# Attention scores as one fp32 matmul of 64 rows per head and query tile, in place of stacked high and low parts

**Profiler page.** The page is one execution under the profiler, slowest core; times in us unless marked ns, Lnnn a source line. Parts: engine busy times, 40 slices in busy tenths (PEclk is TensorE's granted clock), DMA queues, the critical chain, the costliest instruction groups (busy, mean ns, idle before and its releaser), DMA issues.

```text
span 640.2 us, 13375 instructions
## 1 busy us (share of the span) xinstructions
PE 582.7 (91%) x3352; PEld 421.5 (66%) x3353; DVE 460.6 (72%) x986; ACT 355.7 (56%) x832; POOL 287.6 (45%) x502
## 2 busy tenths in 40 slices
PE   3938899999999999999999999999999989999940
PEld 2826567767777776766777777676677557777730
DVE  6675977777878888787778887778778636666615
ACT  2444566666666666666666666666666533333411
POOL 3121444545445454455544445454554505555532
PEclk9967999999999999999999999999999989999975
DMA  6995356655566666655556666666558512112114
GB/s 230 181 236 136 83 150 152 168 135 139 135 149 154 153 154 154 160 153 135 139 135 152 153 155 154 154 154 156 135 139 201 190 42 54 55 54 54 42 59 162
DMA packets 62096, 88.03 MB, mean 138 GB/s; under 512 B 9488, under 2 KB 26768, under 8 KB 61952
## 3 DMA queue, kind: packets, MB, share of 16 engines
q1 hardware_dynamic: 59808, 83.15, 51.8%
q0 software_dynamic: 2272, 4.69, 2.3%
HBM read 12.30 MB, written 8.40 MB: 32 GB/s over the span
## 4 chain that ended last, share of the span: by engine, by line
PE 79%; DVE 6%; DMA 4%; SPq 4%; issue 3%; ACT 1%; POOL 1%; DVEq 0%; POOLq 0%; ACTq 0%
PE bank L1007 17%; PE score L981 10%; PE score L982 9%; PE bank L995 8%; PE extra L995 8%; PE score L1110 6%; PE bank L1017 4%; PE bank L969 4%; SPq L298 2%; PE bank L921 2%; PE bank L923 2%; PE bank L922 2%; PE extra L1127 2%; PE bank L1117 2%; DMA tokens_t<-tokens_t 1%
## 5 line engine op out<-in xcount | busy, mean ns | idle before, releaser
L395 POOL TENSOR_SCALAR probs<-probs,inv_sum 128x512 f32<-128x512 f32 x256 | 174.0, 691 | 239.3 <-DVE inv_sum L751 237.7
L511 ACT ACTIVATE probs<-score,exp_bias 128x512 f32<-128x512 f32 x256 | 173.4, 683 | 49.9 <-DVE exp_bias L745 49.8
L743 DVE TENSOR_REDUCE row_max<-score 128x2 f32<-128x1024 f32 x128 | 156.6, 1223 | 49.4 <-PE score L982 49.2
L521 ACT ACTIVATE late<-bank 128x512 f32<-128x512 f32 x128 | 76.3, 596 | 87.7 <-PE bank L995 87.6
L1007 PE MATMUL bank<-late,v_unit 128*64 128x512 f32 x512 | 123.8, 605 | 0.0
L981 PE MATMUL score<-k_hi_stack,q_stack 128*128 128x512 f32 x256 | 114.8, 448 | 3.5 <-DMA k_lo_stack<-k_lo 3.3
L982 PE MATMUL score<-k_lo_stack,q_stack 128*128 128x512 f32 x256 | 102.6, 401 | 0.0
L764 DVE COPY late<-extra 128x512 f32<-128x512 f32 x128 | 87.4, 683 | 9.4 <-PE extra L995 9.4
L981 PEld LDWEIGHTS score<-k_hi_stack,q_stack 128*128 128x128 f32 x256 | 49.2, 192 | 59.5 <-ACT probs L511 48.3
L995 PE MATMUL extra<-ident,probs 128*128 128x128 f32 x512 | 77.9, 275 | 5.2 <-DVE late L764 5.2
L995 PE MATMUL bank<-ident,probs 128*128 128x128 f32 x512 | 77.9, 275 | 4.8 <-POOL probs L395 3.6
(11 more groups left out here) (131 smaller groups left out, 792.1 us busy)
## 6 DMA issues: line engine op xcount, KB each, us to landing
k_hi_stack<-k_hi SPq DMA_DIRECT2D x128, 128.0 KB, 2.3
k_lo_stack<-k_lo SPq DMA_DIRECT2D x128, 128.0 KB, 2.3
w_unit<-wqk_split SPq DMA_DIRECT2D x32, 256.0 KB, 2.3
tokens_t<-tokens_t SPq DMA_DIRECT2D x32, 256.0 KB, 2.3
q_stack<-q_hi SPq DMA_DIRECT2D x64, 128.0 KB, 2.3
q_stack<-q_lo SPq DMA_DIRECT2D x64, 128.0 KB, 2.4
sorted_rows<-rows SPq DMA_DIRECT2D x4, 650.0 KB, 10.9
rows<-sorted_rows SPq DMA_DIRECT2D x39, 65.0 KB, 1.8
```

The costliest lines, as they stand in the source:

```text
L395: nc.gpsimd.tensor_scalar(probs[:, kind, it, :], probs[:, kind, it, :], inv_sum[:, kind, it:it + 1], 1.0, ALU.mult, ALU.mult)\
L511: nc.scalar.activation(probs[:, kind, it, :], score[:, it, :], ACT.Exp, bias=exp_bias[:, kind, it:it + 1], scale=SCALE, accum_out=exp_sum[ ...
L521: nc.scalar.activation(probsT[:, slot, kind, :, it * P:(it + 1) * P], tr_bank[0][:].rearrange("p (j i) -> p j i", i=P), ACT.Copy)\
L743: nc.vector.reduce_max(row_max[:, kind, its], score[:, its, :], AX_X).then_inc(max_ready, 1)
```

**Starting point.**

| | before |
|---|---|
| times of the 3 runs | 643.08, 640.97, 643.39 us (median 643.08) |
| span of the profiled execution | 640.2 us |
| PE busy | 582.7 us (91%) |
| DVE busy | 460.6 us (72%) |
| ACT busy | 355.7 us (56%) |
| POOL busy | 287.6 us (45%) |
| chain that ended last, by engine | PE 79%, DVE 6%, DMA 4%, SPq 4% |

**Task.**

```python
def _L0_attn_ref(h, Wq, Wk, Wv, Wo, gamma, beta):      # H = 16 heads, DH = 64, D = 128
    q = (h @ Wq).reshape(b, s, H, DH)                  # b = 4 sequences of s = 512 tokens
    k = (h @ Wk).reshape(b, s, H, DH)
    v = (h @ Wv).reshape(b, s, H, DH)
    scores = jnp.einsum('bind,bjnd->bijn', q, k) * SCALE
    probs = jax.nn.softmax(scores, axis=2)
    attn_vec = jnp.einsum('bijn,bjnd->bind', probs, v).reshape(b, s, H * DH)
    return _layer_norm(h + attn_vec @ Wo, gamma, beta)

xn = _layernorm(x)
s = _L0_attn_ref(xn, ...)
g = _silu(_L0_ffn_ref(xn, ...))      # mixture of 8 experts, 2 per token, inner width 352
x = x + s * g
```

**Modification.** q and k of a unit are copied from PSUM as plain fp32 into one tile each, head A in partitions 0 to 63 and head B in 64 to 127. The high and low parts, their stacks and the 12 stack DMAs of each unit are gone. A step is now one query tile of both heads: one fp32 matmul of 64 rows and 512 columns for each head, on its own half of the rows, each into a PSUM bank of its own. The maxima, exponentials, scaling and transposes keep their sizes and run over (head A, head B) of one tile where they ran over two tiles of one head. ScalarE copies q and VectorE copies k, where each computed one part of both.

```diff
-        q_hi = sb("q_hi", [P, SEQ], F32R)            # and q_lo, k_hi, k_lo
-        q_stack = sb("q_stack", [P, 2, 2, SEQ], F32R)    # and k_hi_stack, k_lo_stack
+        q_unit = sb("q_unit", [P, 2, SEQ])
+        k_unit = sb("k_unit", [P, 2, SEQ])
...
+        score_pair = [score[:, 0:2, :], score[:, 2:4, :]]
...
-            def stack_unit(u, slot):
-                for heads in (((A,), (B,)) if is_first(u) else ((A, B),)):
-                    for ready, src, stacks in ((q_hi_ready, q_hi, [q_stack[0:DH, slot]]),
...
-                                sp.dma_start(dst[:, h, :].bitcast(F32), src[h * DH:(h + 1) * DH, :].bitcast(F32))\
-                                    .then_inc(stack_loaded[slot][h], 16)
...
-            def copy_hi(u, ready, b, hi, hi_ready):
-                act.wait_ge(ready, u + 1)
-                nc.scalar.activation(hi[:], misc[b][:], ACT.Copy).then_inc(hi_ready, 1)
+            def copy_q(u, slot):
+                act.wait_ge(q_ready, u + 1)
+                nc.scalar.activation(q_unit[:, slot, :], misc[Q_BANK[slot]][:], ACT.Copy).then_inc(q_copied, 1)
...
-            def copy_lo(u, ready_hi, hi, lo, lo_ready, b):
-                dve.wait_ge(ready_hi, u + 1)
-                nc.vector.tensor_tensor(lo[:], misc[b][:], hi[:].bitcast(F32), ALU.subtract).then_inc(lo_ready, 1)
+            def copy_k(u, slot):
+                dve.wait_ge(k_ready, u + 1)
+                nc.vector.tensor_copy(k_unit[:, slot, :], misc[K_BANK[slot]][:]).then_inc(k_copied, 1)
...
-            def scores(n, kind, half, slot, turn):
-                if half == 0:
-                    pe.wait_ge(stack_loaded[slot][kind], 16 * STACK_DMAS * (turn + 1))
+            def scores(n, u, it, slot):
+                if it == 0:
+                    pe.wait_ge(q_copied, u + 1)
+                    pe.wait_ge(k_copied, u + 1)
                 if from_unit(n, 2):
                     pe.wait_ge(exp_ready, 2 * (n - 1))
-                for it in (2 * half, 2 * half + 1):
-                    q = q_stack[:, slot, kind, it * P:(it + 1) * P]
-                    nc.tensor.matmul(score[:, it, :], q, k_hi_stack[:, slot, kind, :], start=True, stop=False)
-                    nc.tensor.matmul(score[:, it, :], q, k_lo_stack[:, slot, kind, :], start=False, stop=True)\
-                        .then_inc(scores_ready, 1)
+                tile = slice(it * P, (it + 1) * P)
+                for kind in (A, B):
+                    of_head = slice(kind * DH, (kind + 1) * DH)
+                    last = nc.tensor.matmul(score_pair[it % 2][:, kind, :], q_unit[of_head, slot, tile],
+                                            k_unit[of_head, slot, :], start=True, stop=True)
+                last.then_inc(scores_ready, 1)
```

More of the change, by code:

```diff
@@ L130, in program @@
         w_unit = sb("w_unit", [D, 2, 2, 2, P], F32R)
-        q_hi = sb("q_hi", [P, SEQ], F32R)
-        q_lo = sb("q_lo", [P, SEQ], F32R)
-        k_hi = sb("k_hi", [P, SEQ], F32R)
-        k_lo = sb("k_lo", [P, SEQ], F32R)
-        q_stack = sb("q_stack", [P, 2, 2, SEQ], F32R)
-        k_hi_stack = sb("k_hi_stack", [P, 2, 2, SEQ], F32R)
-        k_lo_stack = sb("k_lo_stack", [P, 2, 2, SEQ], F32R)
+        q_unit = sb("q_unit", [P, 2, SEQ])
+        k_unit = sb("k_unit", [P, 2, SEQ])
         v_unit = sb("v_unit", [P, 2, BT, P])
[L139 to L142, removed]
+        row_max = sb("row_max", [P, BT, 2])
+        exp_bias = sb("exp_bias", [P, BT, 2])
+        exp_sum = sb("exp_sum", [P, BT, 2])
+        inv_sum = sb("inv_sum", [P, BT, 2])
         probs = sb("probs", [P, 2, BT, SEQ])
@@ L196, in program @@
         unit_loaded = [sem("unit_loaded0"), sem("unit_loaded1")]
-        stack_loaded = [[sem(f"stack_loaded{slot}{kind}") for kind in "AB"] for slot in range(2)]
         q_ready, k_ready, v_ready = sem("q_ready"), sem("k_ready"), sem("v_ready")
-        q_hi_ready, q_lo_ready, k_hi_ready, k_lo_ready, v_copied = (
-            sem("q_hi_ready"), sem("q_lo_ready"), sem("k_hi_ready"), sem("k_lo_ready"), sem("v_copied"))
+        q_copied, k_copied, v_copied = sem("q_copied"), sem("k_copied"), sem("v_copied")
         scores_ready, max_ready, bias_ready, exp_ready = sem("scores_ready"), sem("max_ready"), sem("bias_ready"), sem("exp_ready")
@@ L304, in _ @@
             load_unit(1, 1)
-            stack_unit(0, 0)
             sp.wait_ge(blank_ready, 1)
@@ L310, in _ @@
                 sp.dma_start(by_slot[:, s], rows[:, s:s + 1, :].to_broadcast([P, RINGS, ROW])).then_inc(blank_moved, 16)
-            stack_unit(1, 1)
             sp.dma_start(wo[:], wo_in).then_inc(wo_loaded, 16)
@@ L316, in _ @@
                 load_unit(2 * i + 2, 0)
-                stack_unit(2 * i + 2, 0)
                 load_unit(2 * i + 3, 1)
-                stack_unit(2 * i + 3, 1)
             for c in range(NC):
@@ L388, in _, with normalise @@
             nc.gpsimd.tensor_copy(rows[:, :, D], rows_index[:]).then_inc(blank_ready, 1)
-            def normalise(n, kind, half):
+            def normalise(n, it):
                 pool.wait_ge(inv_ready, n + 1)
                 pool.sem_inc(pool_turn, 1)
-                for it in (2 * half, 2 * half + 1):
+                for kind in (A, B):
                     nc.gpsimd.tensor_scalar(probs[:, kind, it, :], probs[:, kind, it, :],
-                                            inv_sum[:, kind, it:it + 1], 1.0, ALU.mult, ALU.mult)\
+                                            inv_sum[:, it, kind:kind + 1], 1.0, ALU.mult, ALU.mult)\
                         .then_inc(probs_ready, 1)
@@ L418, in unit @@
                 n = STEPS * u
-                normalise(n, A, 0)
-                normalise(n + 1, A, 1)
-                normalise(n + 2, B, 0)
+                normalise(n, 0)
+                normalise(n + 1, 1)
+                normalise(n + 2, 2)
                 scatter()
-                normalise(n + 3, B, 1)
+                normalise(n + 3, 3)
             def staged_again(count):
@@ L501, in _, with exps @@
                 if g == 1:
-                    copy_hi(0, q_ready, Q_BANK[0], q_hi, q_hi_ready)
-                    copy_hi(0, k_ready, K_BANK[0], k_hi, k_hi_ready)
+                    copy_q(0, 0)
             split_hi(1)
-            def exps(n, kind, half):
+            def exps(n, it):
                 act.wait_ge(bias_ready, n + 1)
@@ L509, in exps, with copy_probsT @@
                     act.wait_ge(probsT_ready, 2 * (n - STEPS + 1))
[L510 to L517, removed]
+                for kind in (A, B):
+                    nc.scalar.activation(probs[:, kind, it, :], score_pair[it % 2][:, kind, :], ACT.Exp,
+                                         bias=exp_bias[:, it, kind:kind + 1], scale=SCALE,
+                                         accum_out=exp_sum[:, it, kind:kind + 1]).then_inc(exp_ready, 1)
+            def copy_probsT(n, u, slot, it):
+                if it == 0 and from_unit(u, 2):
                     act.wait_ge(attn_ready, u - 1)
-                it = 2 * half
                 act.wait_ge(probsT_ready, 2 * n + 1)
-                nc.scalar.activation(probsT[:, slot, kind, :, it * P:(it + 1) * P],
+                nc.scalar.activation(probsT[:, slot, A, :, it * P:(it + 1) * P],
                                      tr_bank[0][:].rearrange("p (j i) -> p j i", i=P), ACT.Copy)\
@@ L536, in unit @@
                     copy_attn(u - 2, slot)
+                if is_first(u):
+                    exps(n, 0)
                 if not is_last(u, UNITS):
[L538 to L542, removed]
+                    copy_q(u + 1, nxt)
                 if not is_first(u):
-                    exps(n, A, 0)
+                    exps(n, 0)
                 if from_unit(u, 1):
-                    copy_probsT(n - 2, u - 1, nxt, B, 0)
-                if not is_last(u, UNITS):
-                    copy_hi(u + 1, k_ready, K_BANK[nxt], k_hi, k_hi_ready)
+                    copy_probsT(n - 2, u - 1, nxt, 2)
                 if from_unit(u, 1):
-                    copy_probsT(n - 1, u - 1, nxt, B, 1)
-                exps(n + 1, A, 1)
+                    copy_probsT(n - 1, u - 1, nxt, 3)
+                exps(n + 1, 1)
                 if is_first(u):
                     nc.scalar.activation(z[:], xn[:], ACT.Copy).then_inc(z_copied, 1)
[L555 to L558, removed]
+                copy_probsT(n, u, slot, 0)
+                exps(n + 2, 2)
+                copy_probsT(n + 1, u, slot, 1)
+                exps(n + 3, 3)
             over_units(act, unit)
             copy_attn(UNITS - 2, 0)
-            copy_probsT(STEPS * UNITS - 2, UNITS - 1, 1, B, 0)
-            copy_probsT(STEPS * UNITS - 1, UNITS - 1, 1, B, 1)
+            copy_probsT(STEPS * UNITS - 2, UNITS - 1, 1, 2)
+            copy_probsT(STEPS * UNITS - 1, UNITS - 1, 1, 3)
             copy_attn(UNITS - 1, 1)
@@ L641, in _ @@
             scale_group(2)
-            copy_lo(0, q_hi_ready, q_hi, q_lo, q_lo_ready, Q_BANK[0])
```

(108 more changed lines are left out.)

**Forecast.** The prediction took TensorE to bound the steady units: 643 us, plus 22 us (0.7 us more in each of 32 units), less 8 us at the start, gave about 657 us, with a range of 636 to 700 us.

**Outcome.**

| | before | after |
|---|---|---|
| median of the runs | 643.21 us (640.97 to 643.39, 4 runs) | 657.43 us (653.94 to 660.07, 4 runs) |
| span of the profiled execution | 640.2 us | 658.3 us (its own time 660.07 us) |
| PE busy | 582.7 us | 607.6 us |
| one steady unit | 14.51 us | 15.39 us |
| DMA bytes moved | 88.03 MB | 37.67 MB |

What follows compares the result with a forecast made beforehand.

Steps and rivals of the forecast that it cites:

- TensorE bounds the steady units: Steady units: PE is busy for all 14.51 us, VectorE for 11.38 us, so fewer copies and subtractions buy nothing.
- The two heads on the two halves of the rows overlap: Score block: if row halves overlap as column halves do, a step needs two pairs of about 0.43 us, 0.86 us.
- Changing form costs 0.17 us each time: Score blocks: 0.17 us per switch; two lone blocks take 1.20 us each, two sharing attend's switch 1.03 us each.
- its 3.74 us for the four blocks before: A steady unit's four score blocks before the change: 3.74 us, against 4.46 us forecast after it.
- The start gives back 8 us: Start: without the stack, the 3.34 us wait, part of 2.04 us behind it and some low clock return 8 us.
- The strongest way to the other side: Score blocks: switches into row halves cost almost nothing (0.9 us per block), the start alone decides, about 635 us.
- The worse case, no overlap, 755 us: Score blocks: heads do not overlap, four rounds of 0.465 us per step, about 120 us added; chance near 0.15.

**Why the prediction was right, and which terms were off.**

The main cause of the measured outcome, 657.43 us for 643.21 us, is that each score block now leaves and re-enters the full-array form of TensorE, which every steady unit, bound by TensorE, pays with 0.87 us (15.39 us for 14.51 us). That it is the form, and not fp32, two runs show whose fp32 matmuls are equal in records, columns and weight loads: with the fp32 matmuls over 64 rows of one half a unit took 18.79 us, over all 128 rows 17.67 us. With the score matmuls of the changed kernel alone turned back into four full-array fp32r passes, the kernel took 630.90 us, 26.5 us less. Dropping the stacks and their DMAs gave 11.5 us back at the same time (that same run against 642.45 us of the kernel before beside it), so the loss is 14 us (14.2 us by the medians; the two terms leave 15.0 us, since the kernel before took 642.45 us beside that run and 643.21 us beside the changed kernel).

*TensorE bounds the steady units, and less work on the other engines buys nothing there.* Right. The kernel after still keeps TensorE busy for the whole unit. VectorE's busy time in a unit fell from 11.38 to 10.60 us and the DMA rate from 148 to 38 GB/s, and with the old passes on TensorE the unit stayed at 14.51 us.

*The two heads on the two halves of the rows overlap as two heads on the two halves of the columns do, so a block needs two rounds of 0.43 us.* Right. This was read from another operation (the product with v, eight records in 1.86 us). With both heads put on one half the block took 1.91 us in place of 1.06 us and the kernel 761.39 us. Run twice over, eight records in a block took 1.92 us: each further pair of matmuls costs 0.86 us and nothing more. The Trainium skill, TensorEngine Tiling (Array Packing), Theoretical Speedup, gives up to 2x for a contraction of 64 or less; a block's rounds here take 0.86 us in the place of 1.72 us, which agrees for the rounds alone.

*Changing form costs 0.17 us each time, and a score block directly behind the product with v (attend, which works on halves of the columns) shares a change with it.* The mechanism was right and the size a little small. With the fp32 matmuls run over all 128 rows and over 64 rows of one half, equal in records and columns, a lone block and what surrounds it differ by 0.39 us, 0.2 us for each change; behind attend, where only the way out differs, they differ by 0.15 us before transposes (0.59 for 0.44 us) and 0.20 us before a projection (0.43 for 0.23 us). The Trainium skill, TensorEngine Tiling (Array Packing), Key Properties, says that changing the tiling mode drains the TensorE. The trace agrees that each change takes time, in the late start of the block, in the block, and in the first matmul behind it; that the time is a drain, it does not show. The halves by rows directly behind the halves by columns pay for a change too: the score block takes 1.06 us there as well. Six changes are new in each unit (two for each of the two lone blocks, one for each of the two behind attend): 6 x 0.19 us less the 4 x 0.07 us by which two rounds (0.86 us) undercut the four fp32r passes (0.93 us) make 0.86 us, against 0.87 us measured. The prediction had 0.7 us (its 3.74 us for the four blocks before are 3.72 us by 4 x 0.93, which changes nothing) and 22 us in all; measured are 0.87 us and 26.5 us.

*The start gives back 8 us.* Too small: 11.5 us, of which 10.1 us by the fourth unit's projection of v. The prediction added up two waits (3.34 us for the stacks, part of 2.04 us for the next operands) and some low clock. The waits were sized about right; the slow stretch behind them was not. Windows from the start to that projection, first in the kernel before, then with full-array passes and no stacks (length, then busy us and count of PE, PEld, DVE, ACT and POOL, clock, DMA share, GB/s):

```profile
0.00:89.94 89.94, 63.59 (x292) 47.57 (x294) 60.99 (x166) 39.70 (x87) 26.78 (x61) 0.89 0.68 167
0.00:79.87 79.87, 58.26 (x292) 44.50 (x294) 58.08 (x161) 37.63 (x83) 26.78 (x61) 0.96 0.45 108
```

TensorE idles 26.35 us in the first and 21.61 us in the second, 4.7 us less, and the same 292 matmul records keep it busy for 5.3 us less. Before, matmuls of 512 columns still followed each other at 0.43 us in place of 0.23 us from the end of the wait for the stacks at 46.74 us to 56.99 us (granted clock 0.50 from 40 to 56 us, half of the full 1.00). Without the stacks they did so from 41.45 to 43.30 us, and the granted clock was 1.00 from 44 us on. So less idle time gave back a little under half of the 10.1 us, and fewer matmuls at the low clock the rest.

Why the waits were there: the 24 stack DMAs of the first two units stood in one queue ahead of the third unit's operands, which were asked for 11.6 us earlier in the changed kernel (32.27 for 43.91 us). Moving the second unit's stacks to the front of that queue, with all DMAs kept, took away their wait and made the kernel 1.2% slower (646.50 against 639.04 us), since PE then idled 11.84 us for those operands. How much the stacks' traffic added to their place in the queue was not separated.

So the time forecast, 657 us, was met more closely than its terms were: the loss was forecast 4.5 us too small and the gain 3.5 us too small, and the two errors cancelled. That closeness was luck.

*The strongest way to the other side, that the changes of form cost almost nothing.* It did not happen, but the run with full-array passes shows its size: 630.90 us, where 635 us was named. *The worse case, no overlap, 755 us.* It did not happen either; the run with both heads on one half, which forces it, took 761.39 us.

**What to carry to other kernels.**

Where TensorE is the bound, price a small-contraction matmul on part of the array as its rounds plus about 0.2 us for every change between full and partial form, and count the changes of the whole sequence: here 0.86 us of work carried up to 0.4 us of changes, and doubled work in the block carried no more. Against four full-array fp32r passes (0.93 us) a pair's rounds (0.86 us) save 0.07 us, and a lone block pays 0.39 us; by these figures it would take about six pairs in one block to come out even. That is an estimate, as no run had more than two. When DMAs are dropped from a queue, look for what stood behind them in it and not only at the waits that named them. Price a wait near the start with the matmuls at the low clock that follow it: here the idle time saved was 4.7 us and the matmuls' own time 5.3 us.

**What the runs showed of the hardware that was not expected.**

The profile puts most of a change of form on others' lines. Eight records of 128 columns that took 0.89 us behind full-array matmuls take 1.09 us in the chain behind a half-array block, or, read by the starts of the timeline, 1.00 us with another 0.09 us on the last transposes ahead of the block. A comparison of the changed line alone (four blocks of 1.06 us now; before, two of 0.93 us and two of 1.14 us behind attend) shows only about 0.1 us per unit of the 0.87 us lost.

Over the full array the fp32 form had no price of its own. A block of two fp32 matmuls of 512 columns took 1.72 us in the chain, exactly four times 0.43 us, with the eight records behind it at their usual 0.89 us.

The records of the weight loads (PEld) show where the time of a change lies. First a lone score block and the block behind it in the changed kernel, then the same two with the fp32 matmuls run over all 128 rows (start us, us; in brackets idle time of the loads before; "issue" means that it waited for nothing the profile shows):

```profile
331.10 0.30 PEld L944 LDWEIGHTS score<-k_unit,q_unit 64*128 64x128 f32 x4 [0.17 <-issue]
332.15 0.97 PEld L979 LDWEIGHTS bank<-wo,attnT 128*128 128x128 f32 x8 [0.76 <-issue]
```

```profile
336.25 0.30 PEld L944 LDWEIGHTS score<-k_unit,q_unit 128*128 128x128 f32 x2
...
337.64 0.19 PEld L979 LDWEIGHTS bank<-wo,attnT 128*128 128x128 f32 x1 [0.24 <-issue]
```

Over all rows the first load of the score block starts 0.10 us ahead of its first matmul (at 336.35 us), and that of the block behind it 0.43 us ahead (of 338.07 us). In the changed kernel both start with the matmul itself (331.10 and 332.16 us). One load of 128 columns takes 0.19 us, about as much as one change costs. So the price of a change may be that of a load that no longer hides behind the matmuls ahead of it. That is argued from the records; no run tells it from another cause in the change.
